# Mask bias and row pick of a masked attention in float32r in place of bfloat16

### Which function is being tuned?

```python
def _L1_xattn_ref(q, k, v, w_q, w_k, w_v, w_out, mask):   # N_HEAD 32, N_KV_GROUPS 8, D_HEAD 16
    query = q @ w_q.T
    key = k @ w_k.T
    value = v @ w_v.T
    ...
    scores = jnp.einsum('bghnd,bgsd->bghns', query, key) / D_HEAD ** 0.5
    scores = jnp.where(mask, scores, jnp.finfo(scores.dtype).min)
    attention = jax.nn.softmax(scores, axis=-1)
    out = jnp.einsum('bghns,bgsd->bghnd', attention, value)
    ...
    return out @ w_out.T
...
x = x + _L1_xattn_ref(_layernorm(x, axis=-1), ctx_4096, ctx_4096, ..., mask_SxS2_bk0)
```

### What was edited?

`mask_bias` and `row_pick` become float32r. `row_pick` is built on GpSimd as before, in a new float32 buffer, and VectorE copies it once into the float32r one; those who wait for the constants wait for one more count. The matmul's shape, order and place are the same.

```diff
-        mask_bias = sb("mask_bias", [ROWS, GROUPS, ROWS], BF16)
-        row_pick = sb("row_pick", [ROWS, 2, ROWS], BF16)
+        mask_bias = sb("mask_bias", [ROWS, GROUPS, ROWS], F32R)
+        row_pick_f = sb("row_pick_f", [ROWS, 2, ROWS])
+        row_pick = sb("row_pick", [ROWS, 2, ROWS], F32R)
...
-            gp.memset(row_pick[:, :, :], 0.0).then_inc(zeroed, 1)
+            gp.memset(row_pick_f[:, :, :], 0.0).then_inc(zeroed, 1)
...
-            gp.affine_select(out=row_pick[:, :, :], in_=row_pick[:, :, :], compare_op=ALU.not_equal, fill=1.0, base=0,
+            gp.affine_select(out=row_pick_f[:, :, :], in_=row_pick_f[:, :, :], compare_op=ALU.not_equal, fill=1.0, base=0,
                              pattern=[[0, 2], [-1, ROWS]], channel_multiplier=1).then_inc(consts, 1)
...
-            act.wait_ge(constants_set, 4)
+            act.wait_ge(constants_set, 5)
...
+                dve.wait_ge(consts, 5)
+                dve.tensor_copy(row_pick[:, :, :], row_pick_f[:, :, :]).then_inc(constants_set, 1)
                 dve.wait_ge(ld_mask, 16)
                 dve.tensor_scalar(mask_bias[:, :, :], mask_u8[:, :].unsqueeze(1).broadcast_to([ROWS, GROUPS, ROWS]),
                                   -MASKED, MASKED, ALU.mult, ALU.add).then_inc(constants_set, 1)
...
-            pe.wait_ge(constants_set, 4)
+            pe.wait_ge(constants_set, 5)
```

### What did one profiled run look like?

One profiled execution on the slowest core, in us unless ns is written; L12 is line 12 of the kernel. 1 busy time (PEld: TensorE's weight loads), 2 busy tenths in 40 slices (PEclk: granted clock), 3 DMA queues, 4 the chain that ended last, 5 costly groups with the idle time before them and its releaser, 6 DMA issues.

```text
span 596.6 us, 10929 instructions
## 1 busy us (share of the span) xinstructions
PE 523.2 (88%) x3510; PEld 452.5 (76%) x3510; DVE 383.0 (64%) x855; ACT 279.5 (47%) x618; POOL 199.6 (33%) x170
## 2 busy tenths in 40 slices
PE   0799999999988789999999987959978888887996
PEld 0599999999965667888878866959956777775895
DVE  4566877777667245555555565565667777777567
ACT  0466666566733145334343332301256666666163
POOL 3200000000420441333113204327156666666583
PEclk9999999999999799999999997579999999999899
DMA  6910000002960000000000000026849999995543
GB/s 179 374 61 2 1 0 0 0 0 67 380 259 0 0 2 1 1 1 0 0 0 0 0 2 1 0 67 234 294 125 347 363 356 362 358 358 219 173 145 142
DMA packets 32332, 72.69 MB, mean 122 GB/s; under 512 B 5168, under 2 KB 5680, under 8 KB 31920
## 3 DMA queue, kind: packets, MB, share of 16 engines
q1 hardware_dynamic: 23984, 55.64, 26.0%
q0 software_dynamic: 2560, 8.39, 4.3%
q10 hardware_dynamic: 5760, 8.30, 3.8%
HBM read 49.51 MB, written 22.81 MB: 121 GB/s over the span
## 4 chain that ended last, share of the span: by engine, by line
PE 71%; DVE 12%; issue 8%; ACT 6%; DMA 1%; DVEq 0%; SPq 0%; ACTq 0%
PE banks L1231 9%; PE banks L1176 9%; PE banks L1178 8%; PE banks L1177 8%; PE banks L1350 5%; PE banks L1220 5%; PE banks L1383 4%; DVE Wh L1140 3%; PE banks L1371 3%; ACT SXh L695 3%; PE banks L1213 3%; PE banks L1214 2%; PE banks L1537 2%; PE banks L1447 2%; PE banks L1363 2%
## 5 line engine op out<-in xcount | busy, mean ns | idle before, releaser
L1231 PEld LDWEIGHTS banks<-Vs,PT 128*128 128x128 f32 x512 | 66.8, 191 | 4.9
L535 ACT ACTIVATE Pb<-banks,neg_max 128x512 f32<-128x512 f32 x64 | 44.1, 688 | 51.5 <-DVE neg_max L813 51.5
L1231 PE MATMUL banks<-Vs,PT 128*128 128x64 f32 x512 | 63.9, 268 | 0.0
L813 DVE TENSOR_REDUCE neg_max<-banks 128x1 f32<-128x512 f32 x64 | 43.9, 687 | 23.0 <-PE banks L1214 23.0
L480 POOL TENSOR_TENSOR Wl<-Pb,Wh 128x1024 fp32r<-128x1024 f32 x17 | 40.6, 2389 | 34.5 <-ACT Wh L691 34.5
L621 ACT ACTIVATE PT<-banks 128x512 f32<-128x512 f32 x32 | 19.1, 597 | 67.9 <-PE banks L1371 67.7
L443 POOL TENSOR_TENSOR XNTh<-KTh,block_mask 128x512 fp32r<-128x512 f32 x16 | 16.7, 1043 | 86.5 <-DVE KTl L932 86.5
L480 POOL TENSOR_TENSOR Wl<-PT,Wh 128x1024 fp32r<-128x1024 f32 x16 | 38.7, 2420 | 20.4 <-ACT Wh L691 20.4
L1176 PE MATMUL banks<-Wh,XNTh 128*128 128x256 f32 x128 | 38.3, 299 | 1.9 <-DVE Wl L1142 1.2
L367 POOL TENSOR_SCALAR var_eps<-mean_var 128x4 f32<-128x4 f32 x8 | 2.0, 256 | 113.0 <-DVE mean_var L759 113.0
L1220 PE MATMUL banks<-ident,Pb 128*128 128x128 f32 x256 | 38.5, 273 | 0.0
(11 more groups left out here) (211 smaller groups left out, 1521.4 us busy)
## 6 DMA issues: line engine op xcount, KB each, us to landing
Pb<-in_w_all SPq DMA_DIRECT2D x17, 512.0 KB, 5.6
xs<-zeros SPq DMA_DIRECT2D x8, 1024.0 KB, 14.6
PT<-in_w_all SPq DMA_DIRECT2D x16, 512.0 KB, 5.5
ys<-CTX ACTq DMA_DIRECT2D x31, 256.0 KB, 4.9
Pb<-in_w_all SPq DMA_DIRECT2D x17, 256.0 KB, 4.3
Pb<-xs SPq DMA_DIRECT2D x16, 256.0 KB, 5.7
PT<-in_w_all SPq DMA_DIRECT2D x16, 256.0 KB, 4.5
PT<-xs SPq DMA_DIRECT2D x15, 256.0 KB, 5.6
```

The costliest lines, as they stand in the source:

```text
L535: act.activation(Pb[:, j % 2, 0, :], bank(j % 2), ACT.Exp, bias=neg_max[:, j % 4:j % 4 + 1], accum_out=sums[:, p % 2, 2 * tc + b:2 * tc + ...
L813: dve.tensor_reduce(neg_max[:, j % 4:j % 4 + 1], bank(j % 2), AX.X, ALU.max, negate=True).then_inc(a_max, 1)
L1231: last = pe.matmul(bank(4 + u)[:, tc * P + 64 * b:tc * P + 64 * b + 64], PT[:, j % 2, 0, sc * P:(sc + 1) * P], Vs[:, u, sc, half[b]], star ...
```

### How long did it take before?

| | before |
|---|---|
| median of 3 runs, us | 599.68 (599.38 to 599.95) |
| span of the profiled execution, us | 596.6 |
| PE busy, us (share) | 523.2 (88%) |
| PE weight load (PEld) busy, us | 452.5 (76%) |
| VectorE (DVE) busy, us | 383.0 (64%) |
| ScalarE (ACT) busy, us | 279.5 (47%) |
| GpSimd (POOL) busy, us | 199.6 (33%) |
| chain that ended last: PE, DVE, ACT, issue | 71%, 12%, 6%, 8% |

### What happened to the run time?

Slower: a run takes 0.73% more time than it did.

The changed kernel takes 603.57 us (median of 5 runs, 602.19 to 605.39) against 599.63 us before (5 runs, the three above among them, 598.81 to 599.95): the ratio is 1.0073 with a 95% interval of 1.005 to 1.0096. It is slower, by about 4 us.

What follows compares the result with a forecast made beforehand. The prediction took TensorE to bound the kernel in the second attention, where a nanosecond per unit counts 32 times. It summed 599.7 + 0.6 (float32r load) + 0.1 (VectorE copy) = 600.4 us, range 592.0 to 601.8.

Steps and rivals of the forecast that it cites:

- the likelier cause of the gap around it: Mask matmul, second attention: its 64 contraction rows, held likelier than its type at 60 in 100; then both gaps stay.
- the whole gap: Second attention, each unit: 0.08 us at the mask matmul plus 0.14 at the four transposes behind it, 7.0 us in all.
- one term of the sum: Mask matmul's weight load in float32r: 0.10 us in place of 0.08, 32 times 0.02, so 0.6 us more.
- the price of an open float32r load: Read from the routed experts, 0.22 against 0.12 us: an exposed load at the mask matmul costs 0.10 us.
- strongest way to slower: Mask matmul: the exposed 4-byte load adds as long again as the bfloat16 load of 0.09 us, 32 times, 2.9 us, giving 602.6.
- the 0.37 us of idle on the load path: Ahead of the mask matmul's weight load: read as showing that the load is not pulled ahead and starts with its matmul.
- The copy on VectorE: Extra copy once at the kernel's start: estimated at 0.1 to 0.3 us, mostly off the path, 0.1 in the sum.

### Why the prediction missed

The prediction was 600.4 us in a range of 592.0 to 601.8, 0.7 us above the time before; the kernel took 603.57 us, slower by 0.73%. The main cause is the weight load of the 64-row mask matmul. It runs in the open: it starts only with its own matmul and not behind the one ahead of it. As float32r it takes 0.18 us in place of 0.09, and the mask step of the chain of waits takes 0.43 us in place of 0.32. This happens 32 times, on an engine that is busy without a break from 240 to 340 us, in most of this stage. From the first mask matmul to the last that is 3.2 us.

What held:

- TensorE bounds the second attention, and a loss per unit counts in full. The 0.10 us per unit, 3.2 us in the stage, are still there behind it: the kernel is 4.0 us later at the ranks of the experts and 3.9 us at the median, the 0.7 us from ahead of the stage included.
- The mask matmul differs from its neighbours in two things, its type and its 64 contraction rows, and the prediction took the rows to be the likelier cause of the gap around it. The runs show it: with the mask matmul at 128 rows, with zero weights in the added rows, the kernel took 591.56 us in bfloat16 and 590.89 us in float32r, where the kernel before took 598.65 us on the same chip, and the mask step fell to 0.23 to 0.24 us in both.
- It priced the whole gap at 7.0 us, and that was the right size: with 128 rows in bfloat16 the stage from first to last mask matmul fell from 136.8 to 130.0 us, 6.8 us. Only the change did not take the gap away.
- The Trainium skill (TensorEngine Tiling (Array Packing), Key Properties) says that changing the tiling mode drains the engine. The trace agrees: starts of neighbouring matmuls are 0.31 to 0.34 us apart at the switch into the 64-row form and 0.23 within one form.

What failed is one term of the sum. The prediction read the price of an open float32r load from the routed experts, 0.10 us, which was right: with the mask matmul issued twice in a row, the second starts 0.34 us behind the first, 0.11 over the 0.23 us between neighbours. It then set that 0.10 "in place of" the 0.08 us by which the bfloat16 mask step is longer than its neighbours in the chain of waits, as if these were the price of the bfloat16 load, and so charged 0.02 us per unit, 0.6 us in all. But they are not the price of a load. The mask matmul starts 0.31 to 0.34 us behind the one ahead of it in bfloat16 and in float32r alike, and its load starts only when that gap is over: this is the price of entering the 64-row form, and it stays. Nor is the bfloat16 load in the step behind the mask matmul. The instruction behind it, mostly the first of four transposes, starts 0.31 to 0.32 us after it, and 0.31 to 0.33 us after the second of two mask matmuls, whose load is hidden: about 0.09 us over the 0.23, the price of leaving the form. At 128 rows, too, the bfloat16 load starts with its matmul, and the step is 0.23 us. So the bfloat16 load cost almost nothing, and the float32r load came on top: 0.11 us per unit, 3.5 us for 32 units, and 599.6 + 3.5 is 603.1. The measured stage gives 0.10 per unit.

The range ended below the prediction's own strongest way to slower, a load longer by 0.09 us in the open. That case gave 602.6 us, above the upper end of 601.8, and it came nearest to what happened.

A smaller point: the 0.37 us of idle on the load path ahead of the mask's load was read as the sign of a cost, and the rows were held likelier because either difference alone could keep the load back. Either does keep it back, but the bfloat16 form at 128 rows idles 0.28 us there and loses nothing. So the rows were the cause by another way than that reason, the switch of form, and the choice of them was in part luck. The sign was in the steps of the chain, not in the idle of the load path.

The copy on VectorE, put at 0.1 to 0.3 us, sets the next instruction back by 0.14 us. The 0.7 us by which the first mask matmul came later (211.5 for 210.8 us) are not shown to be the change's: 0.54 us of delay stood on VectorE ahead of the copy, and in the run with two mask matmuls, which has the same copy, the first of them starts at 210.1 us, earlier than in the kernel before.

### What carries over to other kernels?

Before a matmul is changed to cure a gap around it, list all the ways in which it differs from its neighbours; here the change removed the harmless one, the type, and kept the one that costs, the 64 contraction rows. Where such a matmul stands among 128-row ones, pad it to 128 rows, with zero weights in the added ones: that took the kernel from 598.65 to 591.56 us without any change of type. And when a step is longer than its neighbours, split the excess into its parts before one of them is priced: the gap ahead of the matmul, its weight load, and the gap behind it. Issuing the instruction twice in a row does that in one run, as the second shows the step without the gap ahead and with its load hidden.

### What was not expected of the hardware?

- A lone 64-row matmul among 128-row ones pays on both sides: its start comes 0.08 to 0.11 us late, and the start behind it 0.08 to 0.10 us late even when the load costs nothing. Four transposes behind it then take 0.49 to 0.50 us to the next start in place of about 0.44. With bfloat16 weights that is 6.8 us in 31 units, 0.22 us each. Two in a row pay it once.
- The 64-row form does not shorten anything here: for the second of two such matmuls in a row the step is 0.23 us, the same as with 128 rows.
- A bfloat16 load of 128 x 128 between float32r matmuls starts with its own matmul (0.28 us of idle, 0.10 us long) and costs nothing, while a float32r load of 64 x 128 in the open costs 0.11 of its 0.18 us.
